# GpSimd makes the high and low weight parts of six experts, and the second layer runs in parts for eight more units

## The chip, the cores and the metric

The kernel runs on one core of one Trainium2 chip. A core has five engines with an instruction queue each: TensorE (PE, its weight loads as PEld), VectorE (DVE), ScalarE (ACT), GpSimd (POOL) and SyncE (SP), and 16 DMA engines. The metric is device time in microseconds, the median of several runs; lower is better.

## The reference: what is computed

`x` is 8 samples of 128 tokens with 128 features. Four layers follow each other; only the second one, a mixture of experts, is touched by the change:

```python
x = L0(x, condition)      # three small MLPs, one picked per sample, residual, layer norm
# L1: layer norm, normalisation over tokens with a gamma and beta made from a subject's embedding, then
probs = softmax(h_flat @ router_w);  gates, idx = top_k(probs, 2);  gates = gates / gates.sum(-1)
combine = zeros(N, E).at[arange(N)[:, None], idx].add(gates)          # N = 1024 tokens, E = 8 experts
hid  = relu(einsum('nd,edf->nef', h_flat, exp_w1) + exp_b1)           # D = 128, FF = 512
eout = einsum('nef,efd->ned', hid, exp_w2) + exp_b2
x = x + einsum('ned,ne->nd', eout, combine)
x = L2(x, domain)         # adapter of 32 features, one of 16 matrices picked per sample, residual, layer norm
x = L3(x, theta, phi)     # rotation of pairs of features
```

All eight experts are computed for all tokens and weighted by `combine`.

## The kernel before: tiling, stages and order of work

Features lie on the partitions. The tokens are worked on in halves of four samples (512 tokens, columns of a tile). An expert on a half is a *slot*; `SLOTS` gives their order as (first sample, last sample, expert). A slot has four *chunks* n of 128 hidden features. For each chunk TensorE makes the first layer (`hidden(n)`), ScalarE adds the bias and clamps at zero (`relu(n)`), and TensorE adds the chunk to the slot's output in the second layer (`output(n)`). Two chunks of 512 columns share a *unit* u, a buffer of 1024 columns: chunks 0 to 15 (slots 0 and 1 in halves of two samples, 256 columns, units 0 to 3), 16 to 19 (slot 2, units 4 and 5), 20 to 23 (slot 3, units 6 and 7), 24 to 27 (slot 4), 28 to 31 (slot 5, which is expert 0 on the second half), and so on.

The first layer multiplies in three passes of a faster format (`fp32r`): high part of the weights by high part of `h`, low by high, high by low. The high part `w1h` of a weight is its copy in that format (a copy by ScalarE, L539), the low part `w1l` is the weight less that copy (a subtraction by VectorE, L757). The second layer has two forms. For a unit with `split_unit(u)`, units 12 to 27, it runs in three such passes as well (L1257, L1258, L1259), for which ScalarE writes the relu twice (`hid`, L597, and its high part `hidh`, L601) and VectorE the low part `hidl` (L949, 1024 columns); it also needs `w2h` (L546) and `w2l` (L763) of the expert. For other units it is one multiplication in plain `f32` (L1266).

Every engine's order is written out by hand. ScalarE goes through the units (`relus(u)`) with other work placed between them: `normed(4, 8)`, which makes `z` of the second half, `styled(2)`, which makes its `h`, the weight copies, `turned_gates`, `adapter_rows`. VectorE's list stands at L1009 to L1112. GpSimd makes the inverse roots of the norms (L472) and issues the DMAs that add a slot's gated output to the sum (`add_out`, L483), and copies eight adapters (L491). On TensorE `output(n)` follows `hidden` at a distance of `early(n)` chunks, 7 for n below 24 and 4 after; `turn_gates(g)` (L1213) turns the gates of a half, `to_features(2)` (L1193) turns `z` of the second half, `route(g)` (L1206) makes the router's logits and `adapter_products(g)` (L1221) the adapters.

Of the kernel before, what the change touches and what calls it, by code (L numbers as in the profile page):

```python
# [35 lines left out]
SECOND = (1, 5, 2, 3, 6, 7, 4)  # L36
# [5 lines left out]
LAST_SUMMED = 13  # L42
LAST_ADDED = (NE - 2, NE - 3)
FIRST_SPLIT = 12
LAST_SPLIT = 28
NW = 6
# [67 lines left out]
def build(nc, x_feat, cols, ints, angles, w_l0, w_small, rows, w1, w2, consts, out):  # L114
    ctx = ExitStack()
    with ctx:
# [226 lines left out]
        w2_hi = sem("w2_hi")  # L343
        w2_lo = sem("w2_lo")
# [115 lines left out]
        def _(pool):  # L460
# [23 lines left out]

            def pick_adapters():
# [20 lines left out]
            for s in range(4, LAST_SUMMED):  # L506
                if s != LAST_OF_FIRST:
                    add_out(s)
            inverse_root(n4, 0, 4)
# [5 lines left out]
        def _(act):  # L515
# [18 lines left out]
            def first_high(e):  # L534

                act.wait_ge((ld_first if e < 2 else ld_rest)[0], 16)
                if e >= NW:
                    act.wait_ge(hid_used, SLOT_END[LAST_USE[e - NW]])
                A_(w1h[e % NW][:], w1raw[:, e, :], ACT.Copy).then_inc(w1_hi, 1)  # L539

            def second_high(e):

                act.wait_ge((ld_first if e < 2 else ld_rest)[1], 16)
                if e >= NW:
                    act.wait_ge(hid_used, SLOT_END[LAST_USE[e - NW]])
                A_(w2h[e % NW][:], w2raw[:, e, :], ACT.Copy).then_inc(w2_hi, 1)  # L546
# [39 lines left out]
            def relu(n):  # L586
# [42 lines left out]
            for u in range(NU):  # L629
                relus(u)  # L630
                if u == 1:
# [28 lines left out]
                if u == 13:  # L660
                    second_high(3)
                if u == 14:
                    first_high(6)
                    second_high(6)
                if u == 16:
                    first_high(7)
                    second_high(7)
                    adapter_rows(0)
                if u == 17:
                    second_high(4)  # L670
# [10 lines left out]
        def _(dve):  # L681
# [72 lines left out]
            def first_low(e):  # L754

                dve.wait_ge(w1_hi, e + 1)
                V.tensor_tensor(w1l[e % NW][:], w1raw[:, e, :], w1h[e % NW][:].bitcast(F32),  # L757
                                ALU.subtract).then_inc(w1_lo, 1)

            def second_low(e):  # L760

                dve.wait_ge(w2_hi, SECOND.index(e) + 1)
                V.tensor_tensor(w2l[e % NW][:], w2raw[:, e, :], w2h[e % NW][:].bitcast(F32),  # L763
                                ALU.subtract).then_inc(w2_lo, 1)
# [281 lines left out]
            first_low(2)  # L1046
            split_styled(1)
            best_logits(0)
# [3 lines left out]
            first_low(3)  # L1052
# [407 lines left out]
```

## Time and profile before

| | us |
|---|---|
| median of 3 runs (146.96 to 147.62) | 147.26 |
| the profiled execution: its own time | 146.89 |
| its span in the profile | 145.1 |
| TensorE busy | 137.0 |
| ScalarE busy | 96.9 |
| VectorE busy | 92.5 |
| GpSimd busy | 26.5 |

A row's busy time is that of the instruction on its engine; an idle time in square brackets is that of the engine just ahead of the row, with what ended it. The 1.8 us between the span and the time of the same execution lie outside of the kernel's instructions. Consecutive rows of VectorE and ScalarE overlap by some 0.1 us, so the distance from start to start is less than the duration.

### The profile page before, as it was taken

The page shows a single profiled execution, that of the slowest core. Times are in us where ns is not written, and L with a number is a line of the kernel's source. Part 1 is how long each engine was busy: PE and PEld are TensorE (multiplying, and loading weights), DVE is VectorE, ACT ScalarE, POOL GpSimd, SP SyncE. Part 2 cuts the span into 40 slices and gives each one's busy share as a digit, 9 for nine tenths or more (in the row PEclk, how much of TensorE's full clock was granted, in tenths as well). Part 3 has the DMA queues.
Part 4 walks back from the last instruction along what each step waited for, and adds up shares of the span by engine and source line. Part 5 has one row for each costly group of instructions (what it writes and reads, how often), then busy time and mean ns, then how long its engine had stood idle before and what let it go on. Part 6 is the DMA issues. An engine that isn't in the chain of part 4 may idle for free.

```text
span 145.1 us, 2189 instructions
## 1 busy us (share of the span) xinstructions
PE 137.0 (94%) x672; PEld 104.5 (72%) x672; DVE 92.5 (64%) x313; ACT 96.9 (67%) x180; POOL 26.5 (18%) x40
## 2 busy tenths in 40 slices
PE   6999998999999999999999979999999999999950
PEld 7876755999988656465667858888888588997540
DVE  0089697965997107379867994682755715943673
ACT  4352798973838906957799998999989753555010
POOL 4001111210023205022355020220220002220110
PEclk9999999999999999999999999999999999999995
DMA  4999940000007700440755379925245102460011
GB/s 106 236 367 441 430 197 0 0 0 0 5 7 229 194 10 0 75 72 5 177 191 85 63 210 265 294 51 120 65 91 104 36 0 55 86 139 16 0 36 36
DMA packets 7195, 16.30 MB, mean 112 GB/s; under 512 B 968, under 2 KB 2176, under 8 KB 6800
## 3 DMA queue, kind: packets, MB, share of 16 engines
q1 hardware_dynamic: 4816, 12.07, 24.3%
q0 software_dynamic: 1936, 3.43, 14.6%
q10 hardware_dynamic: 432, 0.67, 1.3%
q8 instruction: 5, 0.08, 0.2%
q14 instruction: 6, 0.05, 0.1%
HBM read 12.18 MB, written 0.57 MB: 88 GB/s over the span
## 4 chain that ended last, share of the span: by engine, by line
PE 68%; issue 9%; DVE 6%; ACT 5%; DMA 5%; POOL 3%; SPq 1%; DVEq 0%; ACTq 0%; POOLq 0%
PE bank L1266 12%; PE bank L1240 8%; PE bank L1244 8%; PE bank L1241 8%; PE bank L1257 5%; PE bank L1259 5%; PE bank L1258 5%; DMA xf<-x_feat 5%; POOL n_inv L472 2%; PE bank L1139 2%; PE bank L1270 2%; PE bank L1278 2%; PE bank L1285 2%; PE bank L1131 2%; PE bank L1221 1%
## 5 line engine op out<-in xcount | busy, mean ns | idle before, releaser
L597 ACT ACTIVATE w2m<-bank,wsm 128x512 f32<-128x512 f32 (+1 forms) x60 | 35.2, 610 | 11.1 <-PE bank L1244 10.4
L1240 PE MATMUL bank<-hsh,w1h 128*128 128x512 f32 (+1 forms) x80 | 35.1, 438 | 0.3 <-DVE hsh L856 0.3
L1244 PE MATMUL bank<-hsl,w1h 128*128 128x512 f32 (+1 forms) x80 | 28.0, 350 | 0.0
L1241 PE MATMUL bank<-hsh,w1l 128*128 128x512 f32 (+1 forms) x80 | 27.9, 348 | 0.0
L1266 PE MATMUL bank<-w2m,w2raw 128*128 128x256 f32 (+1 forms) x72 | 24.3, 451 | 0.0
L949 DVE TENSOR_TENSOR hidl<-w2m,hidh 128x1024 fp32r<-128x1024 f32 x12 | 14.7, 1223 | 14.9 <-ACT hidh L601 14.9
L601 ACT ACTIVATE hidh<-bank,wsm 128x512 fp32r<-128x512 f32 x32 | 22.2, 694 | 0.0
L472 POOL TENSOR_TENSOR n_inv<-n_v,expo 128x2 f32<-128x2 f32 (+1 forms) x12 | 10.1, 842 | 58.9 <-DVE n_v L780 58.9
L1240 PEld LDWEIGHTS bank<-hsh,w1h 128*128 128x128 f32 x80 | 15.0, 188 | 6.4 <-issue 3.4
L1241 PEld LDWEIGHTS bank<-hsh,w1l 128*128 128x128 f32 x80 | 15.1, 189 | 4.2 <-issue 2.4
L1244 PEld LDWEIGHTS bank<-hsl,w1h 128*128 128x128 f32 x80 | 15.0, 188 | 2.4 <-DVE hsl L858 0.4
L597 ACT ACTIVATE hid_more<-bank,wsm 128x512 f32<-128x512 f32 (+1 forms) x20 | 11.5, 602 | 6.7 <-PE bank L1244 6.1
L1266 PEld LDWEIGHTS bank<-w2m,w2raw 128*128 128x128 f32 x72 | 12.7, 189 | 3.0 <-issue 1.4
L1257 PE MATMUL bank<-hidh,w2h 128*128 128x512 f32 x32 | 12.8, 401 | 0.0
L1259 PE MATMUL bank<-hidl,w2h 128*128 128x512 f32 x32 | 12.6, 395 | 0.0
L1258 PE MATMUL bank<-hidh,w2l 128*128 128x512 f32 x32 | 12.5, 391 | 0.0
L771 DVE BATCH_NORM_STATS2 n_st<-bank 128x6 f32<-128x128 f32 x24 | 5.6, 285 | 10.6 <-PE bank L1193 7.2
L531 ACT ACTIVATE branch<-bank,colt 128x256 f32<-128x256 f32 (+1 forms) x15 | 7.7, 542 | 6.9 <-PE bank L1131 5.6
L483 POOL DMA_DIRECT2D branch<-z x7 | 6.0, 863 | 32.3 <-DVE z L966 28.5
L483 POOL DMA_DIRECT2D branch<-x x6 | 5.2, 860 | 18.7 <-DVE x L966 16.8
L1131 PE MATMUL bank<-xf,wl 128*128 128x256 f32 (+1 forms) x24 | 8.2, 463 | 0.4 <-DMA xf<-x_feat 0.4
L1266 PE MATMUL bank<-hid_more,w2raw 128*128 128x256 f32 (+1 forms) x24 | 8.3, 449 | 0.0
(164 smaller groups left out, 211.7 us busy)
## 6 DMA issues: line engine op xcount, KB each, us to landing
xb<-gates_all SPq DMA_DIRECT2D x7, 256.0 KB, 3.5
cg<-gates_all SPq DMA_DIRECT2D x7, 256.0 KB, 3.9
branch<-z POOLq DMA_DIRECT2D x7, 256.0 KB, 4.3
w1raw<-w SPq DMA_DIRECT2D x1, 1536.0 KB, 10.4
w2raw<-w SPq DMA_DIRECT2D x1, 1536.0 KB, 14.6
branch<-x POOLq DMA_DIRECT2D x6, 256.0 KB, 4.0
rot<-rot_all SPq DMA_DIRECT2D x1, 1536.0 KB, 7.6
w1raw<-w SPq DMA_DIRECT2D x1, 512.0 KB, 7.7
```

Source lines behind the costliest of these rows:

```text
L472: V.tensor_tensor(n.inv[:, lo:hi], n.v[:, lo:hi], expo[:, 0:hi - lo], ALU.pow).then_inc(inv_ready, 1)
L483: pool.dma_start(x2T[g], gated[s % NRING], accum_op=ALU.add).then_inc(out_added[g], 16)
L597: ins = A_(chunk(hid, n), src, ACT.Relu, bias=b)
L601: ins = A_(chunk(hidh, n), src, ACT.Relu, bias=b)
L949: V.tensor_tensor(hidl[u % NBUF][:], hid[u % NHID], hidh[u % NBUF][:].bitcast(F32), ALU.subtract).then_inc(hid_lo, 1)
L1240: M(o, w1h[w][:, cs], high, start=True, stop=False)
L1241: M(o, w1l[w][:, cs], high, start=False, stop=False)
L1244: M(o, w1h[w][:, cs], low, start=False, stop=True).then_inc(hid_mm, 1)
L1257: M(o, w2h[e % NW][:, cs], chunk(hidh, n), start=first, stop=False)
L1258: M(o, w2l[e % NW][:, cs], chunk(hidh, n), start=False, stop=False)
L1259: M(o, w2h[e % NW][:, cs], chunk(hidl, n), start=False, stop=last).then_inc(hid_used, 1)
L1266: M(o, w2raw[:, e, cs], chunk(hid, n), start=first, stop=last).then_inc(hid_used, 1)
```

## The change

GpSimd makes both parts of the weights of experts 2 to 7 in the first layer and of all eight experts in the second: a `tensor_copy` and a subtraction of 128x512 each, 14 pairs, with a wait on `pool_hi` between the two. ScalarE's 13 copies and VectorE's 13 subtractions for them go; those of experts 0 and 1 in the first layer stay. The second layer runs in parts from unit 4 on (`FIRST_SPLIT` 12 to 4), so for 16 more chunks. For units 5, 7, 9 and 11 the high part is no second relu of ScalarE but a copy of 1024 columns by VectorE. `domains`, `centered_up` and `reduced_angles` move ahead of `best_logits(0)` on VectorE, `normed(4, 8)` goes from after unit 6 to after unit 5 on ScalarE, `styled(2)` from after unit 8 to after unit 7, `to_features(2)` from chunk 24 to 23 on TensorE and `adapter_products(1)` from chunk 42 to 45.

```diff
-SECOND = (1, 5, 2, 3, 6, 7, 4)
+SECOND = (2, 3, 4, 0, 1, 5, 6, 7)
-FIRST_SPLIT = 12
+FIRST_SPLIT = 4
+CAST_UNITS = (5, 7, 9, 11)
...
+            def high_and_low(h, low, raw, done):
+
+                parts[0] += 1
+                V.tensor_copy(h, raw).then_inc(pool_hi, 1)
+                pool.wait_ge(pool_hi, parts[0])
+                V.tensor_tensor(low, raw, h.bitcast(F32), ALU.subtract).then_inc(done, 1)
+
+            def first_parts(e):
+
+                pool.wait_ge(ld_rest[0], 16)
+                if e >= NW:
+                    pool.wait_ge(hid_used, SLOT_END[LAST_USE[e - NW]])
+                high_and_low(w1h[e % NW][:], w1l[e % NW][:], w1raw[:, e, :], w1_parts)
...
             inverse_root(n2, 2, 4)
+            first_parts(2)
             inverse_root(n3, 2, 4)
+            second_parts(2)
+            first_parts(3)
+            second_parts(3)
             inverse_root(n1, 4, 8)
+            first_parts(4)
             inverse_root(n2, 4, 8)
+            second_parts(4)
             add_out(0)
             inverse_root(n3, 4, 8)
-            for s in range(1, 4):
-                add_out(s)
+            second_parts(0)
+            add_out(1)
+            second_parts(1)
+            add_out(2)
+            first_parts(5)
+            second_parts(5)
+            add_out(3)
...
-                if split_unit(u):
+                if split_unit(u) and u not in CAST_UNITS:
...
-            first_low(2)
             split_styled(1)
+            domains()
+            centered_up()
+            reduced_angles()
             best_logits(0)
...
-            first_low(4)
...
+            split_hidden(4)
             gate_out(0)
+            split_hidden(5)
             gate_out(1)
             q2 = turned_stats(2)
+            split_hidden(6)
             style_factors(2, q2)
+            split_hidden(7)
             gate_out(2)
             split_styled(2)
+            split_hidden(8)
+            split_hidden(9)
             best_logits(1)
...
+                if u in CAST_UNITS:
+                    V.tensor_copy(hidh[u % NBUF][:], hid[u % NHID]).then_inc(cast_ready, 1)
+                    dve.wait_ge(cast_ready, CAST_UNITS.index(u) + 1)
...
+                if n == 23:
+                    to_features(2)
                 if n == 24:
-                    to_features(2)
                     pe.wait_ge(combT_ready, 1)
                     start_sum(1)
```

On GpSimd this is the stretch of the inverse roots (`n_inv`) before; the 128x2 rows are the first two quarters, the 128x4 rows the second half.

```order
L472 TENSOR_TENSOR n_inv<-n_v,expo 128x2 x6
L472 TENSOR_TENSOR n_inv<-n_v,expo 128x4 x2
L483 DMA branch<-z 128x512
L472 TENSOR_TENSOR n_inv<-n_v,expo 128x4
L483 DMA branch<-x 128x512
```

The same stretch of the changed kernel, on the same engine, begins so:

```order
L475 TENSOR_TENSOR n_inv<-n_v,expo 128x2 x5
L493 CAST w1h<-w1raw 128x512
L495 TENSOR_TENSOR w1l<-w1raw,w1h 128x512
L475 TENSOR_TENSOR n_inv<-n_v,expo 128x2
L493 CAST w2h<-w2raw 128x512
L495 TENSOR_TENSOR w2l<-w2raw,w2h 128x512
L493 CAST w1h<-w1raw 128x512
L495 TENSOR_TENSOR w1l<-w1raw,w1h 128x512
L493 CAST w2h<-w2raw 128x512
L495 TENSOR_TENSOR w2l<-w2raw,w2h 128x512
L475 TENSOR_TENSOR n_inv<-n_v,expo 128x4
```

Each inverse root now has up to six weight instructions ahead of it. On VectorE, from `nmr` (the shift for `normed(4, 8)`) to the factors of the second half, this stood before (`z` and `x` from a bank are `gate_out`, `n_st` to `dev_h` are `turned_stats(2)`):

```order
L1057 SCALAR_TENSOR_TENSOR nmr<-n_mv,n_inv 128x4
L966 SCALAR_TENSOR_TENSOR z<-bank,wsm,xb 128x512
L966 SCALAR_TENSOR_TENSOR x<-bank,wsm,cg 128x512
L771 BN_STATS n_st<-bank 128x6 x4
L774 BN_AGGR n_mv<-n_st 128x2 x4
L780 TENSOR_SCALAR n_v<-n_mv,lng 128x4
L838 TENSOR_SCALAR mean_h<-n_mv,colt 128x4
L840 TENSOR_SCALAR dev_h<-mean_h,colt 128x4
L841 TENSOR_TENSOR dev_g<-dev_h,style_g 128x4
```

and this stands there in the changed kernel:

```order
L1070 SCALAR_TENSOR_TENSOR nmr<-n_mv,n_inv 128x4
L962 TENSOR_TENSOR hidl<-hid_more,hidh 128x1024
L979 SCALAR_TENSOR_TENSOR z<-bank,wsm,xb 128x512
L960 CAST hidh<-w2m 128x1024
L962 TENSOR_TENSOR hidl<-w2m,hidh 128x1024
L979 SCALAR_TENSOR_TENSOR x<-bank,wsm,cg 128x512
L781 BN_STATS n_st<-bank 128x6 x4
L784 BN_AGGR n_mv<-n_st 128x2 x4
L790 TENSOR_SCALAR n_v<-n_mv,lng 128x4
L848 TENSOR_SCALAR mean_h<-n_mv,colt 128x4
L850 TENSOR_SCALAR dev_h<-mean_h,colt 128x4
L962 TENSOR_TENSOR hidl<-w2m,hidh 128x1024
```

Three subtractions and a copy of 1024 columns have come in, for units 4, 5 and 6. On ScalarE, after the gates of the first half (`xf<-bank`), units 4, 5, 6 and 7 were written with one relu a chunk before:

```order
L573 ACTIVATE xf<-bank 8x512
L597 ACTIVATE hid_more<-bank,wsm 128x512 x2
L597 ACTIVATE w2m<-bank,wsm 128x512 x4
L564 ACTIVATE z<-x,nmr,n_inv 128x128 x4
L597 ACTIVATE w2m<-bank,wsm 128x512 x2
```

In the changed kernel ScalarE has there:

```order
L608 ACTIVATE xf<-bank 8x512
L632 ACTIVATE hid_more<-bank,wsm 128x512
L636 ACTIVATE hidh<-bank,wsm 128x512
L632 ACTIVATE hid_more<-bank,wsm 128x512
L636 ACTIVATE hidh<-bank,wsm 128x512
L632 ACTIVATE w2m<-bank,wsm 128x512 x2
L599 ACTIVATE z<-x,nmr,n_inv 128x128 x4
L632 ACTIVATE w2m<-bank,wsm 128x512
L636 ACTIVATE hidh<-bank,wsm 128x512
L632 ACTIVATE w2m<-bank,wsm 128x512
L636 ACTIVATE hidh<-bank,wsm 128x512
L632 ACTIVATE w2m<-bank,wsm 128x512 x2
```

Units 4 and 6 have got a second relu for each chunk, and `z` is made one unit earlier.

## Rows read from the trace of the kernel before

**Rows 1.** Part 1 of the page: busy time and share of each engine
```profile
PE 137.0 (94%) x672; PEld 104.5 (72%) x672; DVE 92.5 (64%) x313; ACT 96.9 (67%) x180; POOL 26.5 (18%) x40
```

**Rows 2.** Busy time in one stretch: PE, PEld, DVE, ACT, POOL, granted clock, DMA share, GB/s
```profile
74.42:92.53 18.11, 17.36 (x81) 13.39 (x81) 14.00 (x29) 17.08 (x31) 4.75 (x6) 1.00 0.65 163
```

**Rows 3.** TensorE's timeline, second layer plain and in parts: start, us, engine, line
```profile
69.65 1.02 PE L1266 MATMUL bank<-w2m,w2raw 128*128 128x512 f32 x2
...
71.19 1.02 PE L1266 MATMUL bank<-w2m,w2raw 128*128 128x512 f32 x2
...
87.48 0.40 PE L1257 MATMUL bank<-hidh,w2h 128*128 128x512 f32 x1
...
88.88 0.40 PE L1257 MATMUL bank<-hidh,w2h 128*128 128x512 f32 x1
```

**Rows 4.** TensorE's timeline at four marks: both gate turns, chunk 28, second adapters
```profile
39.18 0.60 PE L1213 MATMUL bank<-cst,comb 128*8 128x128 f32 x4
...
59.57 0.47 PE L1240 MATMUL bank<-hsh,w1h 128*128 128x512 f32 x1 [0.31 <-DVE hsh L856]
...
66.96 0.60 PE L1213 MATMUL bank<-cst,comb 128*8 128x128 f32 x4
...
85.69 1.06 PE L1221 MATMUL bank<-up_c,adapt_one 33*33 33x128 f32 x8 [0.75 <-ACT hs L577]
```

**Rows 5.** ScalarE's timeline: relus of chunks 16 and 17, z of the second half
```profile
43.97 1.38 ACT L597 ACTIVATE hid_more<-bank,wsm 128x512 f32<-128x512 f32 x2 [2.92 <-PE bank L1244]
...
47.99 1.64 ACT L564 ACTIVATE z<-x,nmr,n_inv 128x128 f32<-128x128 f32 x4
```

**Rows 6.** ScalarE's groups of instructions: count, then busy us and mean ns
```profile
L601 ACT ACTIVATE hidh<-bank,wsm 128x512 fp32r<-128x512 f32 x32 | 22.2, 694 | 0.0
L539 ACT ACTIVATE w1h<-w1raw 128x512 fp32r<-128x512 f32 x8 | 5.1, 638 | 0.0
```

**Rows 7.** VectorE's groups of instructions: count, then busy us and mean ns
```profile
L949 DVE TENSOR_TENSOR hidl<-w2m,hidh 128x1024 fp32r<-128x1024 f32 x12 | 14.7, 1223 | 14.9 <-ACT hidh L601 14.9
L757 DVE TENSOR_TENSOR w1l<-w1raw,w1h 128x512 fp32r<-128x512 f32 x8 | 5.4, 680 | 0.0
L856 DVE CAST hsh<-hs 128x512 fp32r<-128x512 f32 x1 | 0.4, 427 | 0.9 <-ACT hs L557 0.9
```

**Rows 8.** VectorE's timeline: combine(0), turned_stats(2), and domains to reduced_angles
```profile
36.16 0.19 DVE L863 COPY logits<-bank 128x32 f32<-128x32 f32 x1 [1.46 <-PE bank L1206]
...
38.82 0.19 DVE L887 TENSOR_TENSOR comb<-comb 128x32 f32<-128x32 f32 x1
...
54.20 0.89 DVE L771 BATCH_NORM_STATS2 n_st<-bank 128x6 f32<-128x128 f32 x4 [6.44 <-PE bank L1193]
...
56.26 0.16 DVE L841 TENSOR_TENSOR dev_g<-dev_h,style_g 128x4 f32<-128x4 f32 x1
...
67.63 0.15 DVE L892 TENSOR_SCALAR domf<-intb 1x8 f32<-1x8 int32 x1
...
70.27 0.18 DVE L917 TENSOR_SCALAR ang<-ang 128x32 f32<-128x32 f32 x1
```

**Rows 9.** GpSimd's timeline: inverse roots and adapter copies
```profile
31.19 0.70 POOL L472 TENSOR_TENSOR n_inv<-n_v,expo 128x2 f32<-128x2 f32 x1 [3.41 <-DVE n_v L780]
40.51 1.01 POOL L472 TENSOR_TENSOR n_inv<-n_v,expo 128x4 f32<-128x4 f32 x1 [8.63 <-DVE n_v L780]
...
73.03 0.21 POOL L491 COPY adapt_one<-wsm 33x33 f32 x1 [0.46 <-issue]
...
75.42 1.25 POOL L491 COPY adapt_one<-wsm 33x33 f32 x1 [0.83 <-issue]
```

**Rows 10.** VectorE's timeline beside two of those GpSimd rows
```profile
31.60 0.16 DVE L841 TENSOR_TENSOR dev_g<-dev_h,style_g 128x2 f32<-128x2 f32 x1
...
75.38 1.23 DVE L949 TENSOR_TENSOR hidl<-w2m,hidh 128x1024 fp32r<-128x1024 f32 x1 [1.06 <-ACT hidh L601]
```

**Rows 11.** DMA issues of the page: the last of the weights, us to landing
```profile
w2raw<-w SPq DMA_DIRECT2D x1, 1536.0 KB, 14.6
```

More of the change, by code:

```diff
@@ L342, in build @@
         w1_lo = sem("w1_lo")
-        w2_hi = sem("w2_hi")
-        w2_lo = sem("w2_lo")
+        pool_hi = sem("pool_hi")
+        w1_parts = sem("w1_parts")
+        w2_parts = sem("w2_parts")
+        cast_ready = sem("cast_ready")
         hid_mm = sem("hid_mm")
@@ L483, in add_out, with second_parts @@
                 pool.dma_start(x2T[g], gated[s % NRING], accum_op=ALU.add).then_inc(out_added[g], 16)
+            parts = [0]
+            def high_and_low(h, low, raw, done):
[8 more added lines that the diff above has]
+                high_and_low(w1h[e % NW][:], w1l[e % NW][:], w1raw[:, e, :], w1_parts)
+            def second_parts(e):
+                pool.wait_ge((ld_first if e < 2 else ld_rest)[1], 16)
+                if e >= NW:
+                    pool.wait_ge(hid_used, SLOT_END[LAST_USE[e - NW]])
+                high_and_low(w2h[e % NW][:], w2l[e % NW][:], w2raw[:, e, :], w2_parts)
             def pick_adapters():
@@ L497, in _ @@
             inverse_root(n2, 2, 4)
+            first_parts(2)
             inverse_root(n3, 2, 4)
+            second_parts(2)
+            first_parts(3)
+            second_parts(3)
             inverse_root(n1, 4, 8)
+            first_parts(4)
             inverse_root(n2, 4, 8)
+            second_parts(4)
             add_out(0)
             inverse_root(n3, 4, 8)
-            for s in range(1, 4):
-                add_out(s)
+            second_parts(0)
[5 more added lines that the diff above has]
+            add_out(3)
             pick_adapters()
-            for s in range(4, LAST_SUMMED):
+            add_out(4)
+            for s in range(5, LAST_SUMMED):
                 if s != LAST_OF_FIRST:
                     add_out(s)
+                if s == 5:
+                    first_parts(6)
+                    second_parts(6)
+                if s == 6:
+                    first_parts(7)
+                    second_parts(7)
             inverse_root(n4, 0, 4)
@@ L534, in first_high @@
             def first_high(e):
[L536 to L546, printed above, removed]
+                act.wait_ge(ld_first[0], 16)
+                A_(w1h[e][:], w1raw[:, e, :], ACT.Copy).then_inc(w1_hi, 1)
             def first_sum(g):
@@ L756, in first_low @@
                 dve.wait_ge(w1_hi, e + 1)
-                V.tensor_tensor(w1l[e % NW][:], w1raw[:, e, :], w1h[e % NW][:].bitcast(F32),
+                V.tensor_tensor(w1l[e][:], w1raw[:, e, :], w1h[e][:].bitcast(F32),
                                 ALU.subtract).then_inc(w1_lo, 1)
[L760 to L764, printed above, removed]
             roots = [0]
@@ L1058, in _ @@
                                    ALU.mult, ALU.mult).then_inc(nmr_ready, 1)
+            split_hidden(4)
             gate_out(0)
+            split_hidden(5)
             gate_out(1)
             q2 = turned_stats(2)
+            split_hidden(6)
             style_factors(2, q2)
+            split_hidden(7)
             gate_out(2)
             split_styled(2)
+            split_hidden(8)
+            split_hidden(9)
             best_logits(1)
             combine(1)
-            second_low(1)
-            first_low(5)
-            second_low(5)
             gate_out(3)
-            domains()
-            centered_up()
-            reduced_angles()
+            split_hidden(10)
+            split_hidden(11)
+            gate_out(4)
             V.memset(gT[A:A + 1, :], 1.0).then_inc(gT_one, 1)
-            second_low(2)
-            gate_out(4)
-            for u in range(FIRST_SPLIT, LAST_SPLIT):
+            for u in range(12, LAST_SPLIT):
                 split_hidden(u)
@@ L1236, in hidden @@
                 if c == 0:
-                    pe.wait_ge(w1_lo, e + 1)
+                    if e < 2:
+                        pe.wait_ge(w1_lo, e + 1)
+                    else:
+                        pe.wait_ge(w1_parts, e - 1)
                     if e == 0:
@@ L1255, in output @@
                     pe.wait_ge(hid_lo, splits_until(u))
[L1256 removed]
+                    pe.wait_ge(w2_parts, SECOND.index(e) + 1)
                     M(o, w2h[e % NW][:, cs], chunk(hidh, n), start=first, stop=False)
@@ L1358, in _ @@
                     adapter_products(0)
-                if n == 42:
+                if n == 45:
                     pe.wait_ge(adapt_out, 1)
```

34 lines of the change are left out of this document (2 added, 32 removed).

## The prediction

> **What bounds the kernel now.** I read the page first: TensorE is busy for 137.0 of 145.1 us, the next engine for 96.9 [rows 1]. Then the stretches: TensorE keeps its full granted clock (1.00, its 2.4 GHz level) while ScalarE is busy for 17.08 of 18.11 us between 74.42 and 92.53 [rows 2], so that is where another engine could hold it up. Then TensorE's own timeline, for its idle times: between 30 and 125 us there are two of note, 0.31 us ahead of chunk 28, which waits for `hsh` of the second half, and 0.75 us ahead of the second `adapter_products`, which waits for ScalarE [rows 4]. The chain that ended last runs on TensorE almost all the way. So the time falls only by TensorE's work or its idle times, and each added job of another engine costs only where TensorE comes to wait for it.
>
> **What TensorE gains.** A chunk of first and second layer takes 71.19 - 69.65 = 1.54 us with the plain second layer and 88.88 - 87.48 = 1.40 us in parts [rows 3]. The second layer runs in parts for 16 more chunks (units 4 to 11): 16 x 0.14 to 0.15 = 2.3 us. Where nothing waits the two idle times, 1.06 us, can go too.
>
> **Prices of the moved work.** Relus and copies of ScalarE last 0.69 and 0.64 us [rows 6]; back to back their starts are 0.57 and 0.53 apart, since such rows overlap by some 0.1. ScalarE loses 13 copies (6.9 us) and gains 8 second relus (4.6 us). VectorE loses 13 subtractions of 0.68 (8.8 us) and gains 8 of 1.22 and 4 copies [rows 7]. A copy of 512 columns takes 0.43, so one of 1024 between 0.43 and 0.86; I take 0.7 [rows 7], 12.6 us in all. Both totals fit into idle time; what matters is order.
>
> GpSimd gets 14 pairs, and no row shows it working on 512 columns. The same pair on ScalarE and VectorE is 0.6 + 0.7 = 1.3 us: the lower end. A GpSimd copy of 33 columns takes 0.21 us [rows 9]; were all of it per column, 512 columns would take 3.3 us and the subtraction with two inputs 6.5, 9.8 us a pair: the upper end. I take 2.0 us, near the lower end, since so short a copy is mostly start-up. What it may cost before someone waits: the fifth inverse root ends at 31.19 - 3.41 = 27.78 us and the sixth is asked for at 31.19 [rows 9], so the first pair has 3.4 us; three pairs stand between the sixth root (31.89) and the seventh, asked for at 40.51 [rows 9], 2.9 us each. The weights' last load takes 14.6 us from an issue in the first microseconds [rows 11] and is in by then. So up to 2.9 us a pair are hidden by GpSimd's idle time; above that each inverse root is late, and the norms behind it.
>
> The Trainium skill ("GPSIMD Engine Reference", § 3.1) states 4497 ns for a subtraction-like `tensor_tensor` of 2048 fp32 columns on GpSimd. An estimate from that page is 1.1 us for 512 columns; the sum would be the same by it.
>
> **The sum, at four marks of TensorE.**
>
> *Turn of the first gates, 39.18 us.* VectorE now does `domains` to `reduced_angles` ahead of `best_logits(0)`: 70.27 + 0.18 - 67.63 = 2.8 us [rows 8]. The room is the idle 1.46 us ahead of 36.16 and the removed subtraction, 0.68 [rows 7, 8]. So `comb`, which was ready at 38.82 + 0.19 = 39.0 us, comes 0.7 us later, and TensorE turns it at 39.8: 0.6 us late.
>
> *Chunk 28, 59.57 us.* ScalarE: the relu of chunk 16, at 43.97 before, from 44.6, then unit 4 four relus (2.3 us) to 46.9, unit 5 two (1.15) to 48.0, `z` 1.6 to 49.6 [rows 5], the first relu pair of unit 6 to 50.8. `hidden(24)` needs that pair's bank and could start at 50.3: 0.5 us of waiting. VectorE: subtraction for unit 4 to 48.1, `gate_out` 0.7, copy and subtraction for unit 5 to 50.7, `gate_out` to 51.4, `turned_stats(2)` 56.26 - 54.20 = 2.1 us [rows 8] to 53.5, subtraction for unit 6 to 54.7. `output(20)` needs it and could start at 53.6: 1.0 us of waiting. Against these 1.5 us stand 8 outputs cheaper by 0.15 (1.2) and the idle 0.31 plus some 0.2 of slow start: chunk 28 comes at 59.8, still 0.2 late. The `h` of the second half is ready before, since `to_features(2)` is earlier.
>
> *Turn of the second gates, 66.96 us.* Before, chunk 28 also waited for its low part inside its three passes; 66.96 - 59.57 = 7.4 us. Now four chunks of 1.40 and `route(1)` with 0.8: 6.4 us. Units 8 and 9 on ScalarE (2.3 + 1.15) and on VectorE (1.2 + 1.9) take less. TensorE is at 66.2, 0.75 us ahead.
>
> *After it.* Four more chunks in parts: 0.6, so 1.35 ahead. ScalarE has no copies from here on, so the wait of 0.75 us before the second adapters [rows 4] goes, which are also called later: 2.1 us ahead. From there the two programs do the same.
>
> *Collisions on the way.* GpSimd now computes for some 28 us beside VectorE. A copy of 33 columns that started at 75.42, with a VectorE subtraction from 75.38 for 1.23 us, took 1.25 us instead of 0.21 [rows 9, 10]: GpSimd stood until VectorE was done. The other way round, VectorE's `dev_g` took its usual 0.16 us at 31.60 inside the root that lasts from 31.19 to 31.89 [rows 9, 10]. I therefore charge little on VectorE: 0.6 us, half of one long GpSimd instruction at a place where TensorE waits for VectorE. Its lower bound is 0, the upper bound is the first rival.
>
> Sum: 2.1 - 0.6 = 1.5 us less than the profiled execution's 146.89, so 145.4. That execution is 0.37 below the median of the runs; against the median I say 147.26 - 1.5 = **145.8 us**. With all waits overestimated the gain reaches 2.3 + 1.06 and the slow start, 3.4 us: 143.9.
>
> **Rivals.**
>
> *VectorE stands behind GpSimd (slower).* If a GpSimd copy or subtraction holds up a VectorE instruction for its whole length, then from 31.9 us, where the second half of the first norms' factors is made, six such instructions (three pairs, 6 us) stand in line, and each lets one VectorE instruction in between. The factors, the masks for `branch_parts(2)` and `split_styled(1)` all come then. About 5 us of the 6 land on VectorE's path to `comb`, which had 0.1 us of slack. TensorE is then 0.6 + 5 late at the first gates, and with later collisions taken as hidden the end is at 146.89 - 2.1 + 5 = 149.8, against the median 150.2; one or two later ones at 0.6 make it 151. It decides from 2.1 us of such waiting on. For it: the copy of 1.25 us shows that the two do shut each other out. Against it: `dev_g` at 31.60, but that root has two columns to read and may be done reading by then.
>
> The Trainium skill ("SBUF — State Buffer", § Who interferes with whom) gives this as a rule: a VectorE instruction with two inputs in SBUF, or a copy in its two-port mode, and a GpSimd instruction that reads SBUF shut each other out for a whole instruction, and whoever starts first goes first. By that rule the case is the one just priced; the trace agrees with it in one direction only, by the copy of 1.25 us.
>
> *The gain is given back (no change).* Collisions of 1.5 to 2.8 us in all, or ScalarE's and VectorE's waits at chunks 24 and 20 that are twice what I have: 147.0 to 147.8, say 147.3. For it: both waits are read off a hand-made order with tenths of slack.
>
> *GpSimd's pair is far longer than 2.9 us (slower).* At the upper end of 9.8 us the five pairs before the eighth root alone end at 77 us instead of 45: over 170 us. It speaks against it that a copy of 33 columns takes 0.21.
>
> *All waits are hidden (faster).* 143.9 to 144.5.
>
> **How the numbers follow.** My forecast 0.48; gain given back 0.18; VectorE behind GpSimd 0.25; long pair 0.03; all hidden 0.06. The likeliest one's own range is 144.6 to 146.5. The range reaches from 144.3 to 150.8: it leaves out the long pair, the worst of the collisions and the best of the hidden case, under 2 in 10. A measurement of this kernel tells 0.5% (0.74 us, so 146.5 and 148.0) from no change. Faster: 0.48 + 0.06 = 0.54; same 0.17; slower 0.29 (the two slow cases and the upper edge of the third).
>
> **What would show it.** Right: the plain second layer keeps only 16 chunk pairs of 256 columns and the last 16; GpSimd's pairs at about 2 us; TensorE idle for about 0.6 us before the first gates, 0.5 before `hidden(24)` and 1.0 before `output(20)`; none before the second adapters. Wrong: VectorE's small instructions (0.16 us) at 0.6 to 1.2 us between 32 and 40, the masks late at `branch_parts(2)`, and the first gates turned after 42 us.

## The result, and the profile after

| | before | changed | ratio |
|---|---|---|---|
| median of 6 runs each (us) | 147.15 | 158.78 | 1.0805 [1.0778, 1.0831] |
| span of the profiled execution | 145.1 | 156.8 | |

The changed kernel is 8% slower, where 1% faster was forecast. The interval lies far above the whole range of the prediction. An execution of a kernel now and then takes 1.5% longer or more at a lower granted clock; such executions are left out of the times and ratios below.

Part 1 of the page of the changed kernel, against [rows 1]:

```profile
PE 138.1 (88%) x688; PEld 109.0 (69%) x688; DVE 114.0 (73%) x312; ACT 95.2 (61%) x175; POOL 59.1 (38%) x68
```

TensorE has nearly the same busy time, and 11.7 us more of span: it waits. VectorE's 114.0 us is the line that matters. By the prices of the prediction it should have 92.5 - 8.8 + 12.6 = 96.3 us; 17.7 us more are booked on it, with one instruction less than before. GpSimd should have 26.5 + 14 x 1.9 = 53 us (1.9 us is the sum of both rows of an unhindered pair below) and has 59.1. Busy time that appears on both without an instruction for it is time in which an instruction has started and stands.

TensorE's timeline of the changed kernel at the marks of [rows 4], with the idle times of note ahead of a row in brackets:

```profile
34.59 0.49 PE L1156 MATMUL bank<-w2m,branch 128*128 128x128 f32 x2 [1.26 <-DVE w2m L737]
...
42.71 0.58 PE L1248 MATMUL bank<-hsh,w1h 128*128 128x256 f32 x1 [3.37 <-ACT w2m L632]
...
45.44 1.05 PE L1218 MATMUL bank<-cst,comb 128*8 128x128 f32 x4
46.28 4.78 PE L1274 MATMUL bank<-w2m,w2raw 128*128 128x256 f32 x16
50.71 0.58 PE L1248 MATMUL bank<-hsh,w1h 128*128 128x512 f32 x1
...
61.96 0.47 PE L1265 MATMUL bank<-hidh,w2h 128*128 128x512 f32 x1 [0.82 <-issue]
...
66.82 0.50 PE L1265 MATMUL bank<-hidh,w2h 128*128 128x512 f32 x1 [1.39 <-DVE hidl L962]
...
70.89 0.47 PE L1265 MATMUL bank<-hidh,w2h 128*128 128x512 f32 x1 [1.01 <-issue]
...
77.39 0.38 PE L1218 MATMUL bank<-cst,comb 128*8 128x128 f32 x2 [0.48 <-DVE comb L897]
...
96.57 0.50 PE L1265 MATMUL bank<-hidh,w2h 128*128 128x512 f32 x1 [2.04 <-DVE hidl L962]
...
101.65 0.40 PE L1226 MATMUL bank<-up_c,adapt_one 33*33 33x128 f32 x2
```

The first gates are turned at 45.44 instead of 39.18, 6.3 us late; the second at 77.39 instead of 66.96, 10.4 late; the end is 11.7 late. More than half of the loss is there by 45 us. The largest single wait, 3.37 us, stands ahead of chunk 12, four chunks before the gates, and the adapters at 101.65 wait for nothing, where 0.75 us stood before. The second largest, 2.04 us for a `hidl`, stands late, at 96.57. Where a row gives "issue", the trace names nobody that the engine waited for; at 61.96 it is VectorE's `hidl`, which started at 60.63, took 1.22 us and so ended at 61.85.

GpSimd's timeline of the changed kernel. L493 is the copy and L495 the subtraction of a pair:

```profile
27.43 0.62 POOL L493 CAST w1h<-w1raw 128x512 fp32r<-128x512 f32 x1
28.13 1.27 POOL L495 TENSOR_TENSOR w1l<-w1raw,w1h 128x512 fp32r<-128x512 f32 x1
31.45 0.70 POOL L475 TENSOR_TENSOR n_inv<-n_v,expo 128x2 f32<-128x2 f32 x1 [2.05 <-DVE n_v L790]
32.09 0.62 POOL L493 CAST w2h<-w2raw 128x512 fp32r<-128x512 f32 x1
32.79 1.26 POOL L495 TENSOR_TENSOR w2l<-w2raw,w2h 128x512 fp32r<-128x512 f32 x1
...
37.34 1.34 POOL L495 TENSOR_TENSOR w2l<-w2raw,w2h 128x512 fp32r<-128x512 f32 x1
...
64.26 1.41 POOL L493 CAST w2h<-w2raw 128x512 fp32r<-128x512 f32 x1
65.76 2.16 POOL L495 TENSOR_TENSOR w2l<-w2raw,w2h 128x512 fp32r<-128x512 f32 x1
...
87.72 0.85 POOL L486 DMA_DIRECT2D branch<-x  x1 [1.45 <-DVE x L979]
88.27 0.92 POOL L493 CAST w1h<-w1raw 128x512 fp32r<-128x512 f32 x1
```

An unhindered pair lasts from 27.43 to 29.40, 1.97 us (2.0 was taken). The same subtraction takes 2.16 at 65.76. VectorE's timeline of the same kernel shows why:

```profile
31.86 0.16 DVE L851 TENSOR_TENSOR dev_g<-dev_h,style_g 128x2 f32<-128x2 f32 x1
32.25 0.47 DVE L858 TENSOR_TENSOR mulT<-n_inv,style_z 128x2 f32<-128x2 f32 x1 [0.23 <-POOL n_inv L475]
32.65 0.15 DVE L859 TENSOR_TENSOR tmpT<-n_inv,dev_g 128x2 f32<-128x2 f32 x1
32.83 1.24 DVE L860 TENSOR_TENSOR addT<-style_b,tmpT 128x2 f32<-128x2 f32 x1
...
35.35 1.25 DVE L1058 TENSOR_TENSOR wsm<-wsm 32x18 f32<-32x18 f32 x1
...
37.46 1.24 DVE L902 TENSOR_SCALAR domf<-intb 1x8 f32<-1x8 int32 x1
38.62 0.15 DVE L903 TENSOR_SCALAR domf<-intb 1x8 f32<-1x8 int32 x1
...
41.89 0.17 DVE L878 TENSOR_TENSOR dtop<-top 128x8 f32<-128x8 f32 x1
...
65.00 1.76 DVE L962 TENSOR_TENSOR hidl<-w2m,hidh 128x1024 fp32r<-128x1024 f32 x1
66.69 0.74 DVE L979 SCALAR_TENSOR_TENSOR z<-bank,wsm,xb 128x512 f32<-128x512 f32 x1
...
87.86 2.42 DVE L962 TENSOR_TENSOR hidl<-w2m,hidh 128x1024 fp32r<-128x1024 f32 x1 [0.43 <-ACT hidh L636]
```

`addT`, two columns, takes 1.24 us from 32.83. GpSimd's subtraction runs from 32.79 to 34.05, and `addT` ends at 34.07. `mulT` from 32.25 ends at 32.72, as GpSimd's copy does (32.71). `tmpT` falls in the gap between the two and takes 0.15. GpSimd's subtraction from 37.34 to 38.68 holds `domf`, eight numbers in one partition, for 1.24 us until 38.70; the next `domf` takes 0.15. And the other way round: `hidl` from 65.00 stands first behind GpSimd's copy, which ends at 65.67, and is done at 66.76; GpSimd's subtraction, started at 65.76, stands in turn behind `hidl` and takes 2.16 us for 1.27. In these rows whoever has started keeps the other standing until it is done. This is the rule of the Trainium skill ("SBUF — State Buffer", § Who interferes with whom) that the first rival was priced by; the trace now agrees in both directions, by the 1.24 us of `addT` and the 2.16 us at 65.76. One row doesn't follow it: `dev_g`, with two inputs in SBUF as well, takes its usual 0.16 us from 31.86, inside the inverse root that lasts from 31.45 to 32.15, and there the measurement decides.

How this becomes 3.37 us ahead of chunk 12 is in ScalarE's timeline of the changed kernel:

```profile
42.09 0.21 ACT L604 ACTIVATE etop<-dtop 128x8 f32<-128x8 f32 x1 [7.17 <-DVE dtop L878]
42.20 2.03 ACT L632 ACTIVATE w2m<-bank,wsm 128x256 f32<-128x256 f32 x5
```

`gate_exp(0)` needs `dtop` of VectorE, which comes at 41.89 + 0.17 = 42.06 us, 5.1 later than in the kernel before. The relu of chunk 8 stands behind it in ScalarE's hand-written order, and TensorE needs that relu's bank for chunk 12. So the wait comes four chunks before the gates, which is where the prediction had looked for it.

Windows of the changed kernel: stretch, length, busy time of PE, PEld, DVE, ACT and POOL, granted clock, DMA share, GB/s.

```profile
42.60:44.00 1.40, 1.29 (x6) 1.29 (x7) 1.19 (x9) 1.40 (x5) 0.00 (x0) 0.50 0.00 0
...
46.00:48.00 2.00, 2.00 (x8) 1.57 (x6) 1.83 (x5) 0.74 (x2) 1.92 (x3) 0.50 0.03 5
48.00:50.00 2.00, 2.00 (x9) 1.75 (x8) 1.97 (x7) 0.00 (x0) 0.52 (x1) 0.84 0.07 18
```

After 3.37 us of idling the granted clock is 0.50, the 1.2 GHz level, until past 48 us; from 50 on it is back at 1.00. The sixteen outputs of 256 columns at 46.28 take 4.78 us.

The wait at 96.57 has the same cause as the first. VectorE's steps for the rotation stand ahead of that `hidl`, and beside GpSimd's two pairs from 88.27 to 93.36 the `hidl` of 87.86 takes 2.42 us instead of 1.22, and the next step, from 90.20, 1.27 instead of 0.17.

### The profile page after: what moved, and what is told of

Its sections match the earlier page's. It is cut to its first block, busy times and chain, and to the rows that moved or that the text cites. A ratio compares the mean times of both kernels' runs of the same rounds, so it can differ in the third digit from the quotient of the medians.

```text
span 156.8 us, 2264 instructions
## 1 busy us (share of the span) xinstructions
PE 138.1 (88%) x688; PEld 109.0 (69%) x688; DVE 114.0 (73%) x312; ACT 95.2 (61%) x175; POOL 59.1 (38%) x68
## 4 chain that ended last, share of the span: by engine, by line
PE 46%; DVE 27%; ACT 11%; issue 7%; DMA 4%; POOL 1%; SPq 1%; DVEq 0%; ACTq 0%
PE bank L1274 7%; PE bank L1248 6%; PE bank L1249 5%; PE bank L1252 5%; DVE hidl L962 5%; DMA xf<-x_feat 4%; PE bank L1265 4%; PE bank L1267 4%; PE bank L1266 4%; ACT hidh L636 3%; ACT w2m L632 3%; DVE hidh L960 2%; PE bank L1278 2%; PE bank L1286 2%; PE bank L1293 2%
## 5 line engine op out<-in xcount | busy, mean ns | idle before, releaser
L962 DVE TENSOR_TENSOR hidl<-w2m,hidh 128x1024 fp32r<-128x1024 f32 x18 | 25.4, 1414 | 14.6 <-ACT hidh L636 14.5
L1265 PE MATMUL bank<-hidh,w2h 128*128 128x512 f32 x48 | 19.5, 406 | 5.7 <-DVE hidl L962 3.4
L1267 PE MATMUL bank<-hidl,w2h 128*128 128x512 f32 x48 | 18.9, 395 | 0.0
L1266 PE MATMUL bank<-hidh,w2l 128*128 128x512 f32 x48 | 18.8, 391 | 0.0
L632 ACT ACTIVATE hid_more<-bank,wsm 128x512 f32<-128x512 f32 (+1 forms) x20 | 11.7, 604 | 8.6 <-PE bank L1252 7.8
L1265 PEld LDWEIGHTS bank<-hidh,w2h 128*128 128x128 f32 x48 | 9.0, 188 | 9.5 <-DVE hidl L962 4.3
L1274 PE MATMUL bank<-w2m,w2raw 128*128 128x256 f32 x48 | 13.6, 410 | 0.0
L495 POOL TENSOR_TENSOR w2l<-w2raw,w2h 128x512 fp32r<-128x512 f32 x8 | 12.1, 1507 | 0.6
L962 DVE TENSOR_TENSOR hidl<-hid_more,hidh 128x1024 fp32r<-128x1024 f32 x6 | 7.7, 1289 | 4.2 <-ACT hidh L636 4.2
L1267 PEld LDWEIGHTS bank<-hidl,w2h 128*128 128x128 f32 x48 | 9.0, 188 | 2.2
L1266 PEld LDWEIGHTS bank<-hidh,w2l 128*128 128x128 f32 x48 | 9.0, 188 | 1.7
## 6 DMA issues: line engine op xcount, KB each, us to landing
w1raw<-w SPq DMA_DIRECT2D x1, 1536.0 KB, 11.6
```

The source lines that it names most:

```text
L495: V.tensor_tensor(low, raw, h.bitcast(F32), ALU.subtract).then_inc(done, 1)
L632: ins = A_(chunk(hid, n), src, ACT.Relu, bias=b)
L1265: M(o, w2h[e % NW][:, cs], chunk(hidh, n), start=first, stop=False)
L1266: M(o, w2l[e % NW][:, cs], chunk(hidh, n), start=False, stop=False)
L1267: M(o, w2h[e % NW][:, cs], chunk(hidl, n), start=False, stop=last).then_inc(hid_used, 1)
L1274: M(o, w2raw[:, e, cs], chunk(hid, n), start=first, stop=last).then_inc(hid_used, 1)
```

## The experiments

**Only the size of GpSimd's instructions.** Same order, same waits; GpSimd works on 4 columns instead of 512. The rest of these buffers is filled with a constant ahead, by 20 GpSimd memsets that the excerpt leaves out, so the outputs are not the reference's.

```diff
-                V.tensor_copy(h, raw).then_inc(pool_hi, 1)
+                V.tensor_copy(h[:, 0:4], raw[:, 0:4]).then_inc(pool_hi, 1)
                 pool.wait_ge(pool_hi, parts[0])
-                V.tensor_tensor(low, raw, h.bitcast(F32), ALU.subtract).then_inc(done, 1)
+                V.tensor_tensor(low[:, 0:4], raw[:, 0:4], h[:, 0:4].bitcast(F32), ALU.subtract).then_inc(done, 1)
```

> The changed kernel, but each of GpSimd's 28 weight instructions works on 4 columns instead of 512 (the buffers are filled with a constant ahead, so the outputs are not the reference's). Order and waits of every engine are as in the changed kernel. Theory 1, VectorE and GpSimd shut each other out: VectorE's busy time falls from 114.0 to about 96 us, the 3.4 us idle of TensorE ahead of chunk 12 and the stretch at the lower granted clock go, and the time is 145 to 147 us. Theory 2, the new order alone (domains ahead of the router, a second relu and z ahead of chunk 24) makes the waits: the time stays above 152 us.

Measured: 145.42 us against 146.77 for the kernel before, ratio 0.9905 [0.9869, 0.9941]. The 13.4 us between this and 158.78 hang on the length of 28 GpSimd instructions (13.2 by the two ratios, since the kernel before took 147.15 us beside the changed one and 146.77 beside this). Part 1 of its page, and TensorE's timeline:

```profile
PE 135.2 (94%) x688; PEld 108.1 (75%) x688; DVE 97.7 (68%) x312; ACT 94.7 (66%) x175; POOL 45.6 (32%) x88
```

```profile
39.62 0.39 PE L1251 MATMUL bank<-hsh,w1h 128*128 128x256 f32 x1 [0.57 <-ACT w2m L635]
...
41.16 0.60 PE L1221 MATMUL bank<-cst,comb 128*8 128x128 f32 x4
41.60 3.62 PE L1277 MATMUL bank<-w2m,w2raw 128*128 128x256 f32 x16
...
52.25 0.51 PE L1251 MATMUL bank<-hsh,w1h 128*128 128x512 f32 x1 [0.35 <-ACT hidh L639]
...
56.10 0.47 PE L1268 MATMUL bank<-hidh,w2h 128*128 128x512 f32 x1 [0.79 <-issue]
```

The waits forecast for the new order were 0.6, 0.5 and 1.0 us; here they are 0.57, 0.35 and 0.79, the first of them ahead of chunk 12 and not at the gates. (The marks stand some 1.5 us late in this execution because its second norms were: their inverse root starts at 28.45 and at 26.78 in the changed kernel's, ahead of any weight instruction.) VectorE is busy for 97.7 us, so 16.3 of the 114.0 are standing. The order by itself is sound and brings about 1.4 us. From chunk 12 to the gates it takes 1.54 us here and 2.73 in the changed kernel, and the sixteen outputs 3.62 against 4.78: that is the half clock.

**Half of the columns.**

```diff
-                V.tensor_copy(h, raw).then_inc(pool_hi, 1)
+                V.tensor_copy(h[:, 0:256], raw[:, 0:256]).then_inc(pool_hi, 1)
```

(the subtraction likewise)

> The changed kernel with GpSimd's 28 weight instructions on 256 of their 512 columns (the rest of the buffers holds a constant, so the outputs are not the reference's). With 4 columns it took 145.4 us, with 512 158.8. If each collision costs about the length of the GpSimd instruction, half the length gives about half of the loss, 150 to 153 us, with VectorE's busy time near 105. If the loss comes from the number of instructions, it stays near 158; if there is slack for short collisions, it falls below 149.

Measured: 149.6 us, ratio 1.0179 [1.0128, 1.0231]. Over the four columns that is 4.2 us, where 512 columns cost 13.4: half of the length costs 31% of the loss. VectorE's busy time is 104.4, 6.7 over 97.7 against 16.3. The loss is steeper than the work, as it would be if slack is used up first; no run takes that reading apart.

**GpSimd's pairs added to the kernel before.** Its own order and its own parts stay; GpSimd does the 14 pairs as well, all into one spare buffer that nobody reads.

```diff
+                V.tensor_copy(spare_h[:], raw).then_inc(pool_hi, 1)
+                pool.wait_ge(pool_hi, parts[0])
+                V.tensor_tensor(spare_h[:], raw, spare_h[:].bitcast(F32), ALU.subtract).then_inc(pool_lo, 1)
+                pool.wait_ge(pool_lo, parts[0])
```

> The kernel before with GpSimd's order of the changed kernel: the 14 pairs are computed into one spare buffer that nobody reads (the subtraction in place), at the same places between the inverse roots and the adds; all else is as before. Theory 1 (VectorE and GpSimd shut each other out): slower by 3 to 8 us, 150 to 155, with VectorE's small instructions at 0.5 to 1.3 us beside the pairs. Theory 2 (order): within 0.5 us of the kernel before.

Measured: 157.06 us against 147.17, ratio 1.0664 [1.0626, 1.0703]. Nothing waits for these pairs except GpSimd's own inverse roots and DMAs, and they cost 9.9 us, more than the 3 to 8 expected. So the loss isn't the new order's; the pairs bring most of it with them. The outputs are the reference's here, so it isn't the constants of the four-column version either that made the difference.

**Early pairs and late pairs apart.** The same addition, once with the first six pairs alone (they run between 27 and 53 us) and once with the last four (experts 6 and 7, between 77 and 95 us). The first of the two leaves out these eight calls of the fourteen. The second has the last four of them alone, so the four pairs in the middle are in neither:

```diff
-            second_parts(0)
             add_out(1)
-            second_parts(1)
             add_out(2)
-            first_parts(5)
-            second_parts(5)
             add_out(3)
...
-                if s == 5:
-                    first_parts(6)
-                    second_parts(6)
-                if s == 6:
-                    first_parts(7)
-                    second_parts(7)
```

> The kernel before with only the first six idle pairs on GpSimd (first layer of experts 2, 3 and 4, second layer of 2, 3 and 4, between 27 and 55 us), computed into a spare buffer. All 14 idle pairs cost 10 us. If the collisions in the narrow order of norms, router and gates make the loss, with the lower granted clock behind them, these six cost 5 to 8 us. If each pair costs the same, 4.2 us.

> The kernel before with only the last four idle pairs on GpSimd (experts 6 and 7, after 85 us, where VectorE has idle time between its subtractions). If only collisions on a path that TensorE waits for cost time: 0.5 to 2.5 us, the one wait ahead of a split unit near 97 us. If each pair costs the same, 2.8 us.

Measured: the six early pairs 149.91 us, ratio 1.0188 [1.0138, 1.0237]; the four late pairs 152.41, ratio 1.0368 [1.0324, 1.0411]. Six early ones cost 2.6 us, less than either value expected, and four late ones 5.1, where far less had been expected. TensorE's timeline with the late pairs has one wait of note:

```profile
86.88 0.50 PE L1292 MATMUL bank<-hidh,w2h 128*128 128x512 f32 x1 [2.91 <-DVE hidl L984]
```

and VectorE's timeline of the same kernel, ahead of that `hidl`:

```profile
77.98 1.89 DVE L984 TENSOR_TENSOR hidl<-w2m,hidh 128x1024 fp32r<-128x1024 f32 x1 [0.95 <-ACT hidh L636]
79.80 1.27 DVE L957 TENSOR_TENSOR trig_d<-trig,cst 8x32 f32<-8x32 f32 x1
...
81.31 0.41 DVE L959 TENSOR_SCALAR nsin<-trig 8x2 f32<-8x2 f32 x1
81.76 1.36 DVE L967 TENSOR_SCALAR branch<-rowp,trig 8x64 f32<-8x64 f32 x1
```

Two pairs of GpSimd from 77.86 to 83.07 hold four of VectorE's instructions: 1.89 for 1.23, 1.27 for 0.17, 0.41 for 0.16 and 1.36 for 0.25, in all 3.1 us. The last three belong to the rotation's coefficients, which stand in VectorE's order ahead of the `hidl` that TensorE waits for; that VectorE sat idle for much of the time here didn't help, as its idle times lie between such chains and not inside them. That the late pairs would be cheap was my expectation, and it fell. The profiled execution took 150.48 us, 3.2 over the kernel before, and this wait of 2.91 us is most of it; the other four took 152.4 to 153.0 at a mean granted clock of 0.965 to 0.972 instead of 0.981. Why they lose 2 us more wasn't seen in a trace, so what the collisions of the late pairs cost is shown for 3.2 of the 5.1 us only.

**GpSimd writes only.** The copy becomes one `memset` of 512 columns, the subtraction three of them in a row, so that GpSimd is busy for about as long and reads nothing.

```diff
-                V.tensor_copy(h, raw).then_inc(pool_hi, 1)
-                pool.wait_ge(pool_hi, parts[0])
-                V.tensor_tensor(low, raw, h.bitcast(F32), ALU.subtract).then_inc(done, 1)
+                V.memset(h.bitcast(F32), 0.01).then_inc(pool_hi, 1)
+                for i in range(3):
+                    parts[0] += 1
+                    pool.wait_ge(pool_hi, parts[0])
+                    V.memset(low.bitcast(F32), 0.01).then_inc(pool_hi if i < 2 else done, 1)
```

> The changed kernel, but GpSimd writes the same tiles with constants (one memset of 0.5 us in place of each copy, three of them, one after the other, in place of each subtraction) and reads nothing from SBUF; the outputs are not the reference's. If only GpSimd's reads shut VectorE out, the time is near that of the four-column version, 145 to 146 us. If its writes do it too for VectorE's copies and one-input instructions, some 1 to 4 us above that. If any GpSimd instruction shuts any VectorE instruction out, near 158 us.

Measured: 148.03 us, ratio 1.0041 [1.0009, 1.0073]. GpSimd is busy for 56.2 us, nearly as long as in the changed kernel (59.1), and 10.8 of the 13.4 us are gone. So it isn't GpSimd's occupation that costs (inverse roots and DMA issues that stand behind the pairs would be late here too), but what it does there: it no longer reads. GpSimd's timeline of this kernel:

```profile
32.37 1.72 POOL L496 MEMSET w2l<- 128x512 f32 x3
34.03 0.52 POOL L492 MEMSET w1h<- 128x512 f32 x1
```

and VectorE's, beside it:

```profile
32.21 0.16 DVE L861 TENSOR_TENSOR addT<-style_b,tmpT 128x2 f32<-128x2 f32 x1
...
33.22 0.17 DVE L1059 TENSOR_TENSOR wsm<-wsm 32x18 f32<-32x18 f32 x1
...
34.00 0.57 DVE L903 TENSOR_SCALAR domf<-intb 1x8 f32<-1x8 int32 x1
```

The instructions with two inputs are back at their own times (`wsm` 0.17 where it was 1.25) while memsets run. A `TENSOR_SCALAR` with one input still stands: 0.57 us instead of 0.15, until the memset of 34.03 is done. More such rows follow in the same chain, and TensorE waits for 1.90 us ahead of chunk 12, where it waited for 0.57 with four columns. That is half of the 2.6 us over the four columns (2.0 by the ratios); where the other half lies wasn't taken apart.

**`domains`, `centered_up` and `reduced_angles` back behind `gate_out(3)`.**

```diff
             split_styled(1)
-            domains()
-            centered_up()
-            reduced_angles()
             best_logits(0)
...
             gate_out(3)
+            domains()
+            centered_up()
+            reduced_angles()
```

> The changed kernel with domains, centered_up and reduced_angles put back behind combine(1) and gate_out(3) on VectorE, where they were. Theory 1: the router comes 3 to 4 us earlier, TensorE's idle time ahead of chunk 12 falls from 3.4 to about 0 and the granted clock does not fall, so 153 to 155 us; the collisions after 60 us stay. Theory 2: it takes away most of the loss, 148 to 150 us.

Measured: 158.22 us, ratio 1.0792 [1.0719, 1.0866], the changed kernel's time again, and neither of the two times expected. TensorE's timeline of it:

```profile
41.86 0.38 PE L1218 MATMUL bank<-cst,comb 128*8 128x128 f32 x2
...
58.04 0.47 PE L1265 MATMUL bank<-hidh,w2h 128*128 128x512 f32 x1 [2.00 <-issue]
...
77.95 0.73 PE L1265 MATMUL bank<-hidh,w2h 128*128 128x512 f32 x1 [3.18 <-issue]
```

The first gates are turned 3.6 us earlier than with the whole change, and all of it is given back in waits of 2.00 and 3.18 us for parts of `hid`. The window of 30 to 80 us of this kernel says why:

```profile
30.00:80.00 50.00, 40.20 (x209) 32.18 (x208) 46.48 (x141) 26.67 (x54) 32.80 (x32) 0.98 0.22 54
```

VectorE is busy for 46.48 of 50 us, and TensorE for 40.20. In the changed kernel it is 44.98 against TensorE's 40.86, in the kernel before 33.24 against 49.69. VectorE has come close to being the bound of this stretch; taking work off one point of its list lets TensorE wait at the next. The 3.18 us need no collision at all: the moved steps take VectorE from 73.92 to 76.72, each at its own length, and the `hidl` that TensorE waits for stands directly behind them.

**TensorE kept busy in the long wait.** Fifteen spare products of 128x128 ahead of chunk 12, in the changed kernel.

```diff
             for n in range(8, 16):
+                if n == 12:
+                    for _ in range(15):
+                        M(bank[4][:, 3 * P:4 * P], ident, ident, start=True, stop=True)
                 hidden(n)
```

> The changed kernel with 15 spare matmuls of 128x128 on TensorE ahead of chunk 12, where it sat idle for 3.4 us and then ran at half its granted clock for some 6 us. They take about 3.3 us and delay nothing. If the granted clock is what makes the loss large: it stays at 1.00 and the time falls by 2 to 3 us. If VectorE is the bound from 30 to 80 us: the clock stays up, TensorE comes to the next waits earlier and waits there longer, and the time falls by less than 1 us.

Measured: 157.58 us, ratio 1.0729 [1.0687, 1.0772]. The granted clock stays at 1.00 from 39 to 50 us, the gates are turned at 44.34 instead of 45.44, and the sixteen outputs take 3.62 us again instead of 4.78. The first product of 512 columns behind them starts at 48.05 instead of 50.71, 2.7 us earlier; at the end 1.2 are left, as `output(20)` now waits for 2.01 us where it waited for 0.82. The clock is a consequence, worth 1.2 of 11.6 us.

**`adapter_products(1)` at chunk 45 in the kernel before, and nothing else.**

```diff
-                if n == 42:
+                if n == 45:
```

> The kernel before with one edit, adapter_products(1) at chunk 45 instead of 42. The wait of 0.75 us ahead of it goes: 0.4 to 0.8 us faster, 146.2 to 146.7 us where the kernel before takes 147.0 to 147.2. The rest of the 1.8 us of the version with the filled windows then comes from the eight chunks in parts.

Measured: 146.76 us against 147.32, ratio 0.9965 [0.9943, 0.9987]. The wait of 0.75 us ahead of the second adapters is gone. A part of the gain that was forecast needs only this line.

**Parts from unit 8 on, without GpSimd.** The kernel before with `FIRST_SPLIT = 8`, the weight parts still by ScalarE and VectorE but placed in their idle stretches, and the adapters at 45. Only part of the edit is shown; ScalarE's copies move likewise.

```diff
-SECOND = (1, 5, 2, 3, 6, 7, 4)
-FIRST_SPLIT = 12
+SECOND = (4, 0, 1, 5, 2, 3, 6, 7)
+FIRST_SPLIT = 8
...
             gate_out(1)
+            V.memset(gT[A:A + 1, :], 1.0).then_inc(gT_one, 1)
+            domains()
+            centered_up()
+            reduced_angles()
+            second_low(1)
+            first_low(5)
+            second_low(5)
+            second_low(2)
             q2 = turned_stats(2)
             style_factors(2, q2)
             gate_out(2)
+            split_hidden(8)
             split_styled(2)
+            split_hidden(9)
...
-                if n == 42:
+                if n == 45:
```

> A version of the kernel before without any GpSimd work on weights: the second layer in parts from unit 8 (8 more chunks instead of 16), all copies still by ScalarE and all subtractions by VectorE, but those of experts 4, 0, 1, 5 and 2 and the small steps (the memset, domains, centered_up, reduced_angles) moved into the windows where both engines were idle ahead of to_features(2), 48 to 54 us; adapter_products(1) at chunk 45. Both theories: 8 x 0.14 = 1.1 us less work and the idle 0.75 us gone, 145.0 to 145.8 us where the kernel before takes 147.0; nothing shuts VectorE out since GpSimd's list is as before.

Measured: 145.32 us against 147.17, ratio 0.987 [0.9839, 0.99]. It is faster than both kernels. GpSimd is at 26.2 us, VectorE at 97.5, ScalarE at 102.3, and TensorE's timeline between 30 and 125 us has one wait of note:

```profile
60.10 0.47 PE L1243 MATMUL bank<-hsh,w1h 128*128 128x512 f32 x1 [0.51 <-DVE hsh L855]
```

Half of the added parts (8 chunks, 8 x 0.14 to 0.15 = 1.2 us by [rows 3]) and the adapters' 0.56 make 1.8 of the 1.85 us measured.

## Why the prediction was wrong

The sum was 2.1 us of gain less 0.6 us of collisions; the step that failed is the second term.

- **TensorE's gain: right in kind, a little too large.** With GpSimd's instructions cut to 4 columns the changed program took 0.9905 of the time before [0.9869, 0.9941], 1.4 us less. Without the 0.6 the sum gives 0.986 (145.2 of 147.26), just outside of that interval. That 0.990, the sum with the 0.6, fits is no proof of the 0.6: the short instructions collide as well, if for less (VectorE is at 97.7 us, its prices give 96.3).
- **GpSimd's pair: right.** 1.97 us where 2.0 was taken. The Trainium skill's figure ("GPSIMD Engine Reference", § 3.1), from which an estimate of 1.1 us was worked out for the subtraction, stands beside the 1.27 us measured; the page's own figure is for an addition.
- **Waits of the new order: right in size, but seen only without the collisions, and the first in another place.** 0.57, 0.35 and 0.79 us where 0.6, 0.5 and 1.0 were forecast; the first stands ahead of chunk 12 instead of ahead of the gates. The wait ahead of the second adapters went.
- **"Collisions on the way": wrong, and nearly the whole error.** The term was 0.6 us and is 13.4 (158.78 - 145.42). The step that failed is the one that let `dev_g` speak for it: at 31.60 it took 0.16 us inside a GpSimd root [rows 9, 10], and "I therefore charge little on VectorE". That root has two columns to read in its 0.70 us. A subtraction takes 0.20 us with 4 columns and 1.27 with 512, so most of its length goes with the columns, and with writes alone most of the loss went. That the root lets `dev_g` through because it is done reading is the likely explanation, not a shown one. The objection stood in the text, under the rival, and got too little weight. The other half of the evidence, a 33-column copy of 1.25 us [rows 9, 10], was the one that carried over.
- **The first rival: right in mechanism, too small.** It put 5 us on the path to `comb` and ended at 149.8 to 151. At the first gates the kernel was 6.3 us late, close to its 5.6, but in part by luck: 1.2 of the 6.3 are the half clock between chunk 12 and the gates (2.73 us for 1.54), which it didn't have. It took the later collisions as hidden, and there lie the other 5.4 us: 4.1 by the second gates, with VectorE busy for 44.98 of 50 us from 30 to 80, and 1.3 behind them, with the wait of 2.04 us at 96.57. It also looked for the wait at the gates, not at chunk 12, where ScalarE's relu stands behind `gate_exp(0)`.
- **"The gain is given back" set its own limit** at 2.8 us of collisions, and so had no room for this either. The long pair did not occur; that all waits are hidden did not either.

What was said to show it wrong is what came: small VectorE instructions at 1.24 us between 32 and 40, the masks 1.26 us late for TensorE, and the gates after 42 us.

A rough price of the standing could have been had from the trace of before, as an estimate made afterwards shows. GpSimd's 28 instructions keep VectorE out for 14 x 1.97 = 28 us. Each VectorE instruction that falls due in such a time stands for what is left of it, and then GpSimd's next one gets in before VectorE's next. VectorE is busy for 64% of the span [rows 1], so 0.64 x 28 = 18 us would have been a rough estimate of what stands on it; 16.3 were measured. In the runs that add pairs to the kernel before it comes out too high each time: 7.6 us for the six early pairs, where VectorE's busy time rose by 6.5 (99.0 against 92.5), and 5.0 for the four late ones, where it rose by 3.9 (96.4). How much of the standing TensorE then feels it doesn't tell: 13.4 us of 16.3 in the changed kernel, 2.6 of 6.5 with the early pairs.

## What to carry to other kernels

GpSimd isn't an idle engine beside VectorE: price a job that reads SBUF there as time taken from VectorE, instruction by instruction, and most where VectorE has chains of tiny instructions on the path. Before such a job is moved, run it on four columns as well: the difference between the two is the price of the collisions, and the short version tells what the new order is worth by itself. Look first for idle stretches of VectorE and ScalarE themselves; here they held half of the added parts, and gave 1.3% where the whole change, freed of its collisions, gave 0.95% (the intervals overlap, so at least as much is what is shown).

## What the hardware showed that was not expected

- The two engines take turns instruction by instruction, and the size of the one that waits doesn't help it: eight numbers in one partition stood for 1.24 us behind 128x512. The inverse root of 128x2 is the exception seen (0.16 us for `dev_g` inside its 0.70).
- A GpSimd `memset` does not hold up VectorE's instructions with two inputs (0.16 and 0.17 us beside it), but it does hold a `TENSOR_SCALAR` with one input from SBUF to SBUF (0.57 instead of 0.15).
- An instruction of VectorE with one of its inputs in a bank of PSUM kept its time beside GpSimd's pair: the `z` at 66.69 takes its usual 0.74 us inside the subtraction that lasts from 65.76 to 67.92.
- One `hidl` of VectorE in the changed kernel took 2.42 us from 87.86, although GpSimd's copy starts at 88.27; a DMA issued by GpSimd lies ahead of it. What held `hidl` for the 0.4 us between is open.
